# Attention and a top-2 mixture of experts: all attention tiles ahead of the experts, b2 through dense gates, addresses computed ahead, second-layer products in a row

## What was changed

The last three attention tiles move ahead of the experts, behind the other thirteen. b2 is no longer added on the experts' results: DVE makes a dense matrix of gates (rows by experts), PE transposes it, ACT copies it, PE multiplies it with the 16 rows of b2, and DVE adds the product to the attention's result, all between attention and the factors of the experts. DVE then only scales each expert result. In the loop over the experts' tiles PE makes all four parts of the first layer first and then the four products of the second layer in a row, and the registers with the addresses of the next tile's weights are worked out at the end of the tile before.

```diff
@@ -69,7 +68,9 @@
         w2 = sb("w2", [P, E, HID], F32)
         probs = sb("probs", [P, 2, S], F32)
         probsT = [sb(f"probsT{n}", [P, 2, G * P], F32) for n in range(2)]
-        b2t = sb("b2t", [P, E, D], F32)
+        b2rows = sb("b2rows", [P, D], F32)
+        dense = sb("dense", [P, NT, E], F32)
+        denseT = [sb(f"denseT{n}", [P, G * P], F32) for n in range(2)]
         ybuf = sb("ybuf", [P, NYB, D], F32)
         wr = sb("wr", [P, E], F32)
         brb = sb("brb", [P, E], F32)
@@ -292,7 +297,7 @@
             for n in range(NW):
                 here = slice(WG * n, WG * n + WG)
                 sp.dma_start(w1[:, here, :], w1_v[:, here, :]).then_inc(w1_in[n], 16)
-            sp.dma_start(b2t[:, :, :], b2.rearrange("(a e) d -> a e d", a=1).broadcast_to([P, E, D])).then_inc(b2_in, 16)
+            sp.dma_start(b2rows[0:E, :], b2).then_inc(b2_in, 16)
             for n in range(NW):
                 here = slice(WG * n, WG * n + WG)
                 sp.dma_start(w2[:, here, :], w2_v[:, here, :]).then_inc(w2_in[n], 16)
@@ -449,7 +454,13 @@
                     for e in HIGH.get(t, ()):
                         high(e)
-            attention(0, NT - LATE)
+            attention(0, NT)
+
+            for g in range(NG):
+                act.wait_ge(denseT_done, g + 1)
+                if g >= 2:
+                    act.wait_ge(b2_done, g - 1)
+                nc.scalar.copy(denseT[g % 2][0:E, :], pT[g % 2][0:E, :]).then_inc(denseT_copied, 1)
             act.wait_ge(cf_done, 1)
             for j in range(TILES):
@@ -462,7 +473,6 @@
                 ins.then_inc(relu_done, 1)
                 for e in HIGH_LATE.get(j, ()):
                     high(e)
-            attention(NT - LATE, NT)
         @block.vector
         def _(dve):
@@ -581,7 +591,11 @@
             dve.wait_ge(ex_done, 1)
             step(dve.tensor_reduce(exsum[:, :], ex[:, :, :], AX.X, ALU.add))
             step(dve.reciprocal(gate[:, 0, :], exsum[:, :]))
-            dve.tensor_tensor(gate[:, 1, :], gate[:, 0, :], gap[:, :], ALU.mult).then_inc(gates_done, 1)
+            step(dve.tensor_tensor(gate[:, 1, :], gate[:, 0, :], gap[:, :], ALU.mult))
+            for k in range(K):
+                step(dve.tensor_tensor(at[:, k, :, :], oh[:, k, :, :], gate[:, k, :, None].broadcast_to([P, NT, E]),
+                                       ALU.mult))
+            dve.tensor_tensor(dense[:, :, :], at[:, 0, :, :], at[:, 1, :, :], ALU.add).then_inc(gates_done, 1)
             def scales(g, bank):
                 s = slice(WG * g, WG * g + WG)
@@ -642,7 +656,14 @@
                         low(e)
                 attended(z - 1)
-            attention(0, NT - LATE)
+            attention(0, NT)
+
+
+            for g in range(NG):
+                dve.wait_ge(b2_done, g + 1)
+                here = slice(G * g, G * g + G)
+                dve.tensor_tensor(xin[:, here, :], pO[g % 2][:, :].rearrange("p (t d) -> p t d", t=G), xin[:, here, :],
+                                  ALU.add).then_inc(b2_added, 1)
             dve.wait_ge(scale_done, NW)
@@ -682,16 +693,12 @@
                                   ALU.subtract).then_inc(xs_lo, 1)
             def y_of(j):
-                load_ids(j)
                 dve.wait_ge(l2_done, j + 1)
                 if j >= NYB:
                     dve.wait_ge(y_sent[j % NYB], 16 * (j // NYB))
-                dve.scalar_tensor_tensor(out=ybuf[:, j % NYB, :], in0=pO[j % 2][:, 0:D], scalar=cf[:, j:j + 1],
-                                         in1=b2t[:, bass.ds(ids[j], 1), :].rearrange("p a d -> p (a d)"),
-                                         op0=ALU.mult, op1=ALU.add).then_inc(y_done, 1)
-
-            dve.wait_ge(b2_in, 16)
-            dve.wait_ge(erow_done, 1)
+                dve.tensor_scalar(ybuf[:, j % NYB, :], pO[j % 2][:, 0:D], cf[:, j:j + 1], None,
+                                  ALU.mult).then_inc(y_done, 1)
+
             dve.wait_ge(cf_done, 1)
             slot_parts(0)
             slot_parts(1)
@@ -719,8 +726,6 @@
                         step(ins)
                 ins.then_inc(res_done, 1)
-            attention(NT - LATE, NT)
-            dve.wait_ge(o_read, NT)
             for n in range(NYL):
                 combine(n)
...
@@ -876,9 +875,38 @@
             scores(0)
             scores(1)
-            attend_after(0, NT - LATE)
-
-            pe.wait_ge(o_read, NT - LATE)
+            attend_after(0, NT)
+
+            def dense_transposes(g):
+                if g < 2:
+                    pe.wait_ge(pt_act, NT)
+                    pe.wait_ge(pt_dve, sum(u % TB + 1 > G for u in range(NT)))
+                else:
+                    pe.wait_ge(denseT_copied, g - 1)
+                for i in range(G):
+                    ins = pe.transpose(pT[g % 2][0:E, i * P:(i + 1) * P], dense[:, G * g + i, :], ident[:, :])
+                ins.then_inc(denseT_done, 1)
+
+            def bias_products(g):
+                pe.wait_ge(denseT_copied, g + 1)
+                if g < 2:
+                    pe.wait_ge(o_read, NT)
+                else:
+                    pe.wait_ge(b2_added, g - 1)
+                for i in range(G):
+                    ins = pe.matmul(pO[g % 2][:, i * D:(i + 1) * D], denseT[g % 2][0:E, i * P:(i + 1) * P], b2rows[0:E, :],
+                                    start=True, stop=True)
+                ins.then_inc(b2_done, 1)
+
+            pe.wait_ge(gates_done, 1)
+            pe.wait_ge(b2_in, 16)
+            dense_transposes(0)
+            dense_transposes(1)
+            for g in range(NG):
+                bias_products(g)
+                if g + 2 < NG:
+                    dense_transposes(g + 2)
+            pe.wait_ge(b2_added, NG)
             pe.wait_ge(factor_done, 1)
             pe.matmul(pO[1][:, 0:TILE_COLS], ones[:, :], spread[:, :], start=True, stop=True).then_inc(cf_made, 1)
@@ -896,69 +924,70 @@
                 if j in XG:
                     pe.wait_ge(slots_in[XG.index(j)], 16)
                 if j < 2:
-                    pe.wait_ge(pt_act, NT - LATE)
-                    pe.wait_ge(pt_dve, sum(u % TB + 1 > G for u in range(NT - LATE)))
+                    pe.wait_ge(denseT_copied, NG)
                 else:
                     pe.wait_ge(xs_lo, j - 1)
                 pe.transpose(pT[j % 2][:, 0:D], slots[:, j, 0:D], ident[:, :]).then_inc(xs_done, 1)
-            def hidden(j, c):
-                x_hi, x_lo = xslot[:, j % NXS, 0, :], xslot[:, j % NXS, 1, :]
-                to = pA(j)[:, c * P:(c + 1) * P]
-                w_hi = w1hi[:, bass.ds(ids[j], 1), c:HID:NCH].rearrange("p a h -> p (a h)")
-                w_lo = w1lo_of[:, bass.ds(ids[j], 1), c:HID:NCH].rearrange("p a h -> p (a h)")
-                pe.matmul(to, w_hi, x_hi, start=True, stop=False)
-                pe.matmul(to, w_hi, x_lo, start=False, stop=False)
-                return pe.matmul(to, w_lo, x_hi, start=False, stop=True)
-
-            def hidden_waits(j):
-                load_ids(j)
+            w1lo_of = w1[:, :, :].rearrange("p e h -> p (e h)").bitcast(F16).rearrange("p (e h) -> p e h", e=E)
+
+            def first_weights(j, c):
+                return [w[:, bass.ds(ids[j], 1), c:HID:NCH].rearrange("p a h -> p (a h)") for w in (w1hi, w1lo_of)]
+
+            def second_weights(r, c):
+                return w2[:, bass.ds(ids[r], 1), c * P:(c + 1) * P].rearrange("p a h -> p (a h)")
+
+            def addresses(j):
+
+                if j < TILES:
+                    load_ids(j)
+                    for c in range(NCH):
+                        for w in first_weights(j, c):
+                            pe.lower_ap(w, for_matmul_weights=True)
+                if j >= 2:
+                    for c in range(NCH):
+                        pe.lower_ap(second_weights(j - 2, c))
+
+            def hidden(j):
                 pe.wait_ge(xs_lo, j + 1)
                 pe.wait_ge(wlo_done, min(j, E - 1) + 1)
                 if j >= NPB:
                     pe.wait_ge(relu_done, j - NPB + 1)
-
-            def result(r, c):
-                w = w2[:, bass.ds(ids[r], 1), c * P:(c + 1) * P].rearrange("p a h -> p (a h)")
-                return pe.matmul(pO[r % 2][:, 0:D], hid[:, r % NHB, c * P:(c + 1) * P], w, start=(c == 0),
-                                 stop=(c == NCH - 1))
-
-            def result_waits(r):
+                x_hi, x_lo = xslot[:, j % NXS, 0, :], xslot[:, j % NXS, 1, :]
+                for c in range(NCH):
+                    to = pA(j)[:, c * P:(c + 1) * P]
+                    w_hi, w_lo = first_weights(j, c)
+                    pe.matmul(to, w_hi, x_hi, start=True, stop=False)
+                    pe.matmul(to, w_hi, x_lo, start=False, stop=False)
+                    ins = pe.matmul(to, w_lo, x_hi, start=False, stop=True)
+                ins.then_inc(l1_done, 1)
+
+            def result(r):
                 pe.wait_ge(relu_done, r + 1)
                 if r >= 2:
                     pe.wait_ge(y_done, r - 1)
                 if r == 1:
```

(45 more changed lines are left out.)

## The program it belongs to

```python
# x is (2, 1024, 128); 16 experts, 2 chosen per row, hidden width 512, all float32
def _L0_attn_ref(x, Wk, bk, Wq, bq, Wv, bv):
    k, q, v = x @ Wk.T + bk, x @ Wq.T + bq, x @ Wv.T + bv
    scores = jnp.einsum('bqd,bkd->bqk', q, k) * d ** (-0.5)
    scores = jnp.where(causal, scores, -jnp.inf)
    return jnp.einsum('bqk,bkd->bqd', jax.nn.softmax(scores, axis=-1), v)

def _L0_ffn_ref(tensor, Wr, br, W1, b1, W2, b2):
    probs = jax.nn.softmax(jnp.einsum('bsd,de->bse', tensor, Wr) + br, axis=-1)
    topv, topi = jax.lax.top_k(probs, 2)
    gate = jnp.sum(jax.nn.one_hot(topi, 16) * topv[..., None], axis=-2)
    h = jax.nn.relu(jnp.einsum('bsd,edh->bseh', tensor, W1) + b1)
    y = jnp.einsum('bseh,ehm->bsem', h, W2) + b2
    return jnp.einsum('bse,bsem->bsm', gate, y)

xn = _layernorm(x)
out = x + _L0_attn_ref(xn, ...) + _L0_ffn_ref(xn, ...)
```

## Baseline

| | before |
|---|---|
| time, median of 3 runs | 218.55 us (217.66 to 218.84) |
| the profiled execution: its own time | 218.43 us |
| the profiled execution: its span | 216.6 us |
| PE, share of the span | 78% |
| DVE / ACT / POOL, share of the span | 51% / 51% / 46% |

### Its profile

How to read it: one execution, slowest core, us unless ns; L and a number is a source line. 1 busy time by engine, 2 the same in 40 slices (tenths; PEclk the granted TensorE clock), 3 DMA queues, 4 the chain that set the end, 5 groups by cost and what they waited for, 6 DMA issues and landing times.

```text
span 216.6 us, 4809 instructions
## 1 busy us (share of the span) xinstructions
PE 170.0 (78%) x1416; PEld 150.9 (70%) x1416; DVE 110.6 (51%) x422; ACT 111.3 (51%) x321; POOL 99.8 (46%) x133
## 2 busy tenths in 40 slices
PE   6879998889896400089999999999998999879700
PEld 6869457467875300079998999989997989846700
DVE  3617984669795600054466344434434434344495
ACT  1882496689895200046586556645654645526100
POOL 7000048888888888200555445534565435550000
PEclk9985799999999955558999999999999999999975
DMA  5899999931111111397000000000001000007533
GB/s 164 294 269 191 402 426 400 408 149 40 40 37 37 39 38 37 100 307 182 23 33 34 25 36 27 4 31 27 36 17 37 14 32 35 14 0 219 170 98 97
DMA packets 22215, 24.74 MB, mean 114 GB/s; under 512 B 2689, under 2 KB 15499, under 8 KB 22064
## 3 DMA queue, kind: packets, MB, share of 16 engines
q1 hardware_dynamic: 19664, 20.20, 30.1%
q0 software_dynamic: 2528, 4.24, 5.6%
HBM read 16.02 MB, written 9.39 MB: 117 GB/s over the span
## 4 chain that ended last, share of the span: by engine, by line
PE 52%; POOL 22%; DVE 8%; issue 7%; ACT 5%; DMA 4%; DVEq 0%; SPq 0%; POOLq 0%; ACTq 0%
PE pO L923 25%; POOL slots_dram L355 14%; POOL tick L357 8%; PE pS L912 6%; PE pS L910 6%; PE pS L911 5%; DVE xin L715 4%; ACT rows L379 3%; PE pT L903 3%; PE pS L756 2%; PE pO L858 2%; PE pO L748 1%; DMA slots<-slots_dram 1%; DMA xin<-in_L_attn_x 1%; DMA slots_dram<-rows,slotrow 1%
## 5 line engine op out<-in xcount | busy, mean ns | idle before, releaser
L461 ACT ACTIVATE xT<-pS,b1t 128x128 f32<-128x128 f32 x188 | 53.5, 369 | 61.6 <-PE pS L912 56.9
L923 PE MATMUL pO<-w,xT 128*128 x376 | 82.7, 305 | 2.0 <-ACT xT L461 1.2
L363 POOL DMA_INDIRECT pairs_dram<-ybuf,pair x47 | 46.2, 983 | 59.4 <-DVE ybuf L689 48.5
L923 PEld LDWEIGHTS pO<-w,xT 128*128 128x128 f32 x376 | 57.0, 193 | 3.4 <-issue 2.8
L355 POOL DMA_INDIRECT slots_dram<-rows,slotrow x32 | 32.2, 1006 | 33.2 <-DVE slotrow L551 24.6
L680 DVE CAST xT<-pT 128x128 f16<-128x128 f32 x47 | 13.7, 291 | 61.2 <-PE pT L903 53.3
L910 PE MATMUL pS<-xT,w1hi 128*128 128x128 f16 x188 | 42.4, 226 | 2.4 <-issue 1.3
L912 PE MATMUL pS<-xT,w 128*128 128x128 f16 x188 | 42.4, 225 | 0.0
L911 PE MATMUL pS<-xT,w1hi 128*128 128x128 f16 x188 | 42.3, 225 | 0.0
L903 PE MATMUL pT<-ident,slots 128*128 128x128 f32 x47 | 13.2, 286 | 18.1 <-DMA slots<-slots_dram 18.1
L910 PEld LDWEIGHTS pS<-xT,w1hi 128*128 x188 | 21.6, 115 | 4.0 <-issue 4.0
(11 more groups left out here) (117 smaller groups left out, 219.4 us busy)
## 6 DMA issues: line engine op xcount, KB each, us to landing
w<-in_L_ffn_W SPq DMA_DIRECT2D x8, 1024.0 KB, 16.5
slots_dram<-slots SPq DMA_DIRECT2D x1, 2860.0 KB, 14.2
slots<-pairs_dram SPq DMA_DIRECT2D x8, 256.0 KB, 5.6
slots<-slots_dram SPq DMA_DIRECT2D x1, 1495.0 KB, 11.1
xin<-in_L_attn_x SPq DMA_DIRECT2D x4, 256.0 KB, 3.2
b2t<-in_L_ffn_b SPq DMA_DIRECT2D x1, 1024.0 KB
out<-xin SPq DMA_DIRECT2D x8, 128.0 KB, 1.8
slots<-slots_dram SPq DMA_DIRECT2D x1, 780.0 KB, 6.7
```

The source lines that it names most:

```text
L363: pool.indirect_dma_start(pairs_dram, bass.IndirectOffsetOnAxis(ap=pair[:, j:j + 1], axis=0), ybuf[:, j % NYB, :], None, bounds_check=NT * ...
L461: ins = nc.scalar.activation(hid[:, j % NHB, here], pA(j)[:, here], ACT.Relu, bias=b1t[:, c, j:j + 1])
L923: return pe.matmul(pO[r % 2][:, 0:D], hid[:, r % NHB, c * P:(c + 1) * P], w, start=(c == 0), stop=(c == NCH - 1))
```

## On the chip

New time over old: 0.927, so faster.

| | before | after |
|---|---|---|
| time, median of 10 runs | 218.44 us (217.66 to 219.22) | 202.95 us (201.75 to 205.95) |
| ratio to before | | 0.927, 95% interval 0.925 to 0.930 |
| the profiled execution: its own time / span | 218.43 / 216.6 us | 201.57 / 199.7 us |
| first expert product | 93.62 us | 96.64 us |
| end of the last expert product | 191.28 us | 180.92 us |

The change is faster by 15.5 us, inside the range that was forecast. Three of the ten runs after (205.28 to 205.95 us) were in a slower state and are left out of the ratio; the other seven have a median of 202.61 us, and the profiled execution, 201.57 us, is among the fastest, so what is read from its profile is about 1 us better than the medians.

The account below looks back on a forecast made before the run. The prediction took the kernel as a chain of stages: attention beside the row scatter, experts on PE, a tail behind the last pair scatter. It summed 218.5 - 5 - 3 - 6 + 1 = 205.5 and predicted 205 us, between 200 and 211.

Parts of the forecast that it names:

- The late attention: At the end, combining waits behind the last attention tile; without it DVE starts on the first chunk earlier, 5 us off.
- The order of products: In the experts' loop, float32 products in a row hold PE less than ones followed by float16; 5 us off over 45 tiles.
- The registers: In the experts' loop, fewer waits for registers, perhaps 1 us more off.
- The clock: Between attention and experts, three tiles and b2 products fill PE's idle 16 us, so experts start at full clock; 3 us off.
- The start: After attention, the serial chain up to the factors ends slightly after the rows land; experts start about 1 us later.
- The way to the other side: In the loop, address blocks stop PE 0.5 us or more per tile, costing 24 us, ending near 228; slower: chance 0.05.

Follow-up runs that it names:

- run 23: No run label: "23 of the 47" counts transposes' signals in the changed kernel with b2 added on each result through a register again, 213.00 us.

## Looking back

### Why the prediction was right, and which of its terms were off

**The outcome and its main cause.** The kernel went from 218.44 to 202.95 us. The larger part, 13.4 of 16.9 us between the profiled spans, came from the loop over the experts' 47 tiles: 84.3 us from its first to its last product instead of 97.7. Three things had to go together there. DVE no longer adds b2 through an address register (with that put back the loop took 97.3 us again); PE makes the second layer's products in a row; and the weights' addresses are worked out a tile ahead. The loops of runs with one part taken back or put in alone show it:

| kernel | DVE without registers | products in a row | addresses ahead | loop, us | time, us |
|---|---|---|---|---|---|
| before | no | no | no | 97.7 | 218.4 |
| b2 through dense gates alone | yes | no | no | 92.1 | 213.5 |
| changed, products interleaved | yes | no | yes | 92.1 | 208.6 |
| changed, addresses at use | yes | yes | no | 90.9 | 207.3 |
| changed, b2 added on each result | no | yes | yes | 97.3 | 213.0 |
| the same, b2 by a fixed number | yes | yes | yes | 84.2 | 200.2 |
| changed | yes | yes | yes | 84.3 | 203.0 |

The first two have three attention tiles behind the experts, the others none. The times also hold what the place of attention and the chain with b2 do outside the loop, so the loops are what to compare. With register work on DVE the other two parts together brought nothing (97.3 against 97.7). Without register work on DVE, neither of them or either one alone left the loop at 91 to 92 us, and only both took it to 84. No run put the order or the addresses alone into the kernel before.

**The sum.** Forecast were 205 us, 5 off at the end, 3 by the clock, 6 in the loop, 1 back at the start. Measured were, in the spans, 6.5 off at the end, 13.4 in the loop with about 1.4 of the clock in it, and 3.0 back at the start. The total was close partly by luck, because errors went against each other: the loop apart from the clock was taken 6 us too small and the end 1.5 us, the clock 1.6 us and the start 2 us too favourable.

**The late attention: right.** The step was that the pairs' loads had been issued long before the last attention tile was done, so DVE could start on the first chunk. After the change the first addition comes 2.7 us after the first issue instead of 9.9 (the forecast reckoned with 4.5 to 5.6 us, hence 5 us off instead of 6.5), and the stretch from the last product to the first addition fell from 13.6 to 7.1 us. With the three tiles put back alone the kernel took 206.17 us, 3.2 more, and its profiled span was 4.5 longer: 6.5 us back at the end, less 1.9 at the start, because the chain with b2 is then over before the rows land.

**The order of products: right in kind, and slightly more than taken.** The step compared 0.27 us for a float32 product that a float16 one follows with 0.234 in a row, and took 5 us. Measured were 1.89 and 1.73 us per tile, 0.16 times 45 tiles, about 7 us; with the interleaved order back alone, the loop was 7.8 us longer. In the profile a float16 weight load takes 115 ns and a float32 one 192 ns on average, so a float32 load may find less to hide behind after a change of kind; that this is the cause of the 0.04 to 0.05 us per change was not tried. The Trainium skill, "TensorE: Matmul & The Clock Gate", section "Weight-path perf modes", says that the fast weight load is on for 128 weights that are not FP32; the two durations agree with it in direction.

**The registers: sized far too small, and DVE's not priced.** The step was "fewer waits for registers perhaps 1 more"; it named no engine, and the only other price on addresses was one on PE. On PE, with the addresses at use again and nothing else undone, the loop was 6.6 us longer and the kernel 4.4 us slower. On DVE it was more: with b2 added through a register again the loop was 13.0 us longer (97.3 against 84.3), and with the very same addition by a fixed number all of it was gone (84.2). The row that should have warned stood in the trace of before: tiles 2.54 us apart between tiles of 1.89, and an average of 2.01. Over 42 tiles that is 5 us of pauses, and the forecast gave them no cause and no price; it looked at one undisturbed tile and multiplied its saving.

DVE's waits ahead of the cast, in the kernel before (waiting line, what ended the wait, us in total, times, longest):

```profile
DVE xT L680 <- PE pT L903: 35.1, 31, 2.3
DVE xT L680 <- PE pS L912: 7.7, 7, 1.7
```

And in the kernel after:

```profile
DVE xT L691 <- PE pT L930: 34.8, 43, 1.6
...
DVE xT L691 <- PE pS L962: 0.9, 1, 0.9
```

Before, seven of them were not ended by the transpose that feeds the cast and lasted up to 1.7 us; after there is one of 0.9. In the run where it cost most, with b2 added through a register in the changed kernel, the cast started late every third tile or so, 1.7 us after the start of POOL's third scatter in a row, and what was late was the transpose's signal: by the trace's record of semaphores it came 1.6 to 2.0 us after the transpose's end, the cast 0.02 us behind it, and PE's signals came in bursts while PE itself had gone on. In that run 23 of the 47 transposes' signals came over 0.05 us late, in the kernel before 4 of the 40 recorded, in the six kernels without registers on DVE none of those recorded. How register work on DVE holds PE's signals up is open. The addition's operand in SBUF is not the cause: by a fixed number, the same addition beside the same number of scatters ran without these pauses. The Trainium skill, "SBUF — State Buffer", section "Who interferes with whom", says that a DVE instruction with at most one SBUF input, outside the two-port modes, does not contend with GpSimd; that run agrees, 342 ns for the addition with its one SBUF operand beside the scatters and 343 ns for the scaling without it.

**The clock: wrong.** The step was that PE, kept busy through the 16 us, would meet the experts at full clock, worth 3 us. PE was busy to 93.0 and the clock was at half from 93 to 100 nevertheless. The last link of the chain (factors, one small product, the first parts of the rows) left PE 1.1 us of work in 3.6, and the clock was down from the beginning of that gap; what brought it down was not tried. Of the experts' stretch 3.4 us ran at half clock instead of 6.1, which is worth an estimated 1.35 us, half of the difference.

**The start: too short by 2 us.** The chain of transposes, copies, products and additions for b2 ended with its last addition at 93.7, when the rows had been there since about 92, and the factors still follow it. With b2 added by a fixed number instead, and so without this chain, the experts started at 94.4 instead of 96.6 and the kernel took 200.2 us: the chain costs about 2 us (1.8 between the profiled spans, 2.7 between the medians) and buys the 13.

**The way to the other side** that was named, 0.5 us per tile for a block of addresses, did not come: twelve addresses, in six instructions of 69 to 79 ns, at the end of a tile left it at 1.73 us.

### What to carry to other kernels

Compare the average pace of a loop with the pace of an undisturbed turn before pricing a change to it: the difference is a cost of its own, and here its cause sat on an engine that was only half busy. Run-time addresses on an engine that feeds the critical one can cost more than their own duration (here 13 us for 6.8 us of register instructions on DVE), so look for a form of the computation that needs none there, even if it costs a few us once. When parts of a change act on one loop, take each back alone and put one in alone: here they gated one another, and the one part that was put in alone shortened the loop by 5.6 us, the three together by 13.4.

### What the runs showed of the hardware that was not expected

- Register work on DVE: one address per addition, 57 ns in the trace, 47 times, 2.7 us in all, and four reads of up to twelve numbers, 4.1 us in all. With it the loop was 13.1 us longer than with a fixed address (97.3 against 84.2), and signals of PE's transposes came up to 2.0 us after the transposes' ends; without it none of those recorded came more than 0.05 us late.
- The granted clock fell right after the chain with b2: PE had been 98% busy in the 3 us before 93.0 (transposes, and products over 16 partitions), and the window 93.0 to 93.5 already shows 0.57. In the kernel before it held 1.00 for about 1 us after the last product of the attention stage, at 73.9, and was at 0.50 from 76 on:

```profile
74.00:75.00 1.00, 0.00 (x0) 1.00 0.04 13
75.00:76.00 1.00, 0.00 (x0) 0.82 0.21 67
76.00:77.00 1.00, 0.00 (x0) 0.50 0.00 0
```

These are windows of PE in the kernel before (stretch, length, PE's busy time, granted clock, DMA share, GB/s); the next two are of the kernel after.

```profile
92.50:93.00 0.50, 0.45 (x5) 1.00 1.15 318
93.00:93.50 0.50, 0.00 (x0) 0.57 1.14 270
```
